# AdaLN layer on 8 cores: the modulation's first rows in fp32 pieces between the tiles of x, the key and query weights as cast loads behind them, seven buffers of x, and the first sums on TensorE

## The diff under test

The modulation rows 1 and 0 are loaded by SyncE as sixteen fp32 pieces of 128 by 1024, one behind each tile of x, into four buffers, and VectorE copies each to bf16 (`cast`). The cast loads of keys and queries start once four pieces are copied. x has seven buffers in the first sequence and three in the second. The stores of zeros and the load of the constants move from tile 4 to tile 17. The first sequence's column sums are products with a column of ones, added up in two banks of PSUM (`u_sum`), copied out by ScalarE before `gram_rest`, and turned into a column (`u_col`); the second sequence's stay sums on VectorE. Key and query rows move from tiles 6 and 7 of the second sequence to 2 and 3, the products `gk` from two per tile from tile 8 on to one per tile from 4 and two from 12.

```diff
--- before.py
+++ after.py
@@ -65,8 +65,17 @@
-ROWS_AT = (5, 6, 7)
-G_K = 8
+ROWS_AT = (2, 3)
+GK_AT = (0,) * 4 + (1,) * 8 + (2,) * 4
+XB = [i % 7 for i in range(NT)] + [i % 3 for i in range(NT)]
+XBP = [max([j for j in range(i) if XB[j] == XB[i]], default=-1) for i in range(NU)]
+XBN = [XB[:i + 1].count(XB[i]) for i in range(NU)]
+NCK = 2 * NCHUNK
 NE = NT + 1
@@ -133,7 +142,6 @@
     WM3 = at("WM3", [128, NCHUNK, HID], BF16, 3 * W16)
-    WM7 = at("WM7", [128, NCHUNK, HID], BF16, 7 * W16)
     WM0 = at("WM0", [128, NCHUNK, HID], BF16, 0)
     SC = NEXP * W16
@@ -144,7 +152,10 @@
     HR = at("HR", [128, NT, HID], BF16, SC)
     WM4 = [at(f"WM4{i}", [128, NCHUNK, HID], BF16, SC + W16 * i) for i in range(2)]
-    xb = [at(f"xb{i}", [128, HID], F32, 2 * W16 + 4096 * i) for i in range(3)]
+    xb = ([at(f"xb{i}", [128, HID], F32, 2 * W16 + 4096 * i) for i in range(3)]
+          + [at(f"xb{i + 3}", [128, HID], F32, 7 * W16 + 4096 * i) for i in range(4)])
+    ck = [at(f"ck{i}", [128, HID], F32, 6 * W16 + 4096 * i) for i in range(4)]
     hg = [at(f"hg{i}", [128, HID], BF16, SC + 2048 * i) for i in range(NHG)]
     hgT = [at(f"hgT{i}", [128, NCHUNK, 128], BF16, SC + 16384 + 2048 * i) for i in range(3)]
@@ -168,6 +179,8 @@
     ysb += [at(f"ysb{i}", [128, HID], F32, RE + 4096 * (i - 1)) for i in range(1, NYS)]
     A0 = at("A0", [128, NCHUNK, HID], BF16, RE)
+    WM1 = at("WM1", [128, NCHUNK, HID], BF16, RE)
     AK = [A0, WK]
@@ -191,8 +204,8 @@
     ucolb = at("ucolb", [128, NCHUNK], BF16, RE + 24256)
     nid = at("nid", [128, HID], BF16, RE + 20480)
-    zero = at("zero", [128, HID], F32, SC + 16384)
-    zerob = at("zerob", [128, HID], BF16, SC + 20480)
+    zerob = at("zerob", [128, HID], BF16, RE + 16384)
+    zero = zerob.bitcast(F32)
     top = RE + 18432
...
@@ -393,30 +408,41 @@
     def pe(t):
         def mod_first(j):
-            W, ps = ((WM3, psG), (WM7, psC[:, 512:1024]))[j]
-            t.wait_ge(d_wm[j], 16)
+            W, ps = ((WM3, psG), (WM1, psC[:, 512:1024]))[j]
+            t.wait_ge(v_ck, NCHUNK * (2 - j))
             for c in range(NCHUNK):
                 for k in range(NCHUNK):
                     m = t.matmul(ps[:, 2 * c:2 * c + 2], W[:, k, 128 * c:128 * c + 128],
                                  csil[:, k, :], start=(k == 0), stop=(k == NCHUNK - 1))
             m.then_inc(t_md, 1)
-        def u_row(n):
-            ps = psR[n]
-            if n == 0:
-                t.wait_ge(v_cs, 2)
-            else:
-                t.wait_ge(s_g, GE + 3)
-            t.wait_ge(v_sm, 5 * n + 2)
+        def u_sum(u):
+            for h in range(2):
+                m = t.matmul(psR[0][h][0:1, :], onesb[:, 0:1], halves(HR[:, u, :])[h],
+                             start=(u == 0), stop=(u == NT - 1))
+            if u == NT - 1:
+                m.then_inc(t_r, 1)
+        def u_col():
             for k in range(NCHUNK):
-                m = t.matmul(ps[k // 4][0:1, 128 * (k % 4):128 * (k % 4) + 128],
+                m = t.matmul(psC[:, 640 + k:641 + k], urow[0][0:1, 128 * k:128 * k + 128],
+                             onesb[0:1, 0:1], start=True, stop=True)
+            m.then_inc(t_uc, 1)
+        def u_row():
+            t.wait_ge(s_g, GE + 3)
+            t.wait_ge(v_sm, 5)
+            for k in range(NCHUNK):
+                m = t.matmul(psR[1][k // 4][0:1, 128 * (k % 4):128 * (k % 4) + 128],
                              ucolb[:, k:k + 1], id128[:], start=True, stop=True)
             m.then_inc(t_r, 1)
         def k_rows(n):
-            t.wait_ge(v_sm, 5 * n + 5)
+            t.wait_ge(v_sm, 5 * n + 3)
             if n == 0:
                 t.wait_ge(d_wk, 16)
             t.wait_ge(s_r, 6 * n + 2)
@@ -516,7 +542,9 @@
             us = range(4 * c, 4 * c + 4)
             if c == 0:
-                if n:
+                if n == 0:
+                    t.wait_ge(s_r, 2)
+                else:
                     t.wait_ge(s_t, 2 * NCHUNK)
                     t.wait_ge(v_mid, 1)
             for u in us:
@@ -755,35 +783,40 @@
             return ev, nxt
         t.wait_ge(s_sil, 1)
+        t.wait_ge(v_one, 1)
         for i in range(NT):
             turn(i)
             gram_first(i)
+            u_sum(i)
         for c in range(4):
             gram_rest(0, c)
         t.wait_ge(s_g, GE)
         mod_first(1)
         mod_first(0)
+        u_col()
+        a = 0
         for w in range(NT):
             turn(NT + w)
             if w < NCHUNK - 1:
                 gram_turn(0, w)
             if w in ROWS_AT:
-                (u_row, k_rows, q_row)[ROWS_AT.index(w)](0)
-            a = 2 * (w - G_K)
-            if a >= 0:
+                (k_rows, q_row)[ROWS_AT.index(w)](0)
+            if GK_AT[w] >= 1:
                 gk(0, a)
-            if a >= 1:
+                if a:
+                    energy(0, a - 1)
+                a += 1
+            gram_first(NT + w)
+            if GK_AT[w] >= 2:
+                gk(0, a)
                 energy(0, a - 1)
-            gram_first(NT + w)
-            if a >= 0:
-                gk(0, a + 1)
-                energy(0, a)
+                a += 1
         energy(0, NT - 1)
         energy_rows(0)
         for c in range(4):
             gram_rest(1, c)
             if c == 0:
-                u_row(1)
+                u_row()
             elif c == 1:
                 mid_sel(0)
                 k_rows(1)
@@ -854,41 +887,49 @@
         def by_channel():
             for j, (to, ps) in enumerate(((scol, psG), (ccol, psC[:, 512:1024]))):
-                v.wait_ge(t_md, 2)
+                v.wait_ge(t_uc, 1)
                 v.tensor_scalar_add(to, ps[:, 0:16].rearrange("p (k n) -> p k n", n=N_SEQ),
                                     float(j)).then_inc(v_cs, 1)
-        def tile_sums(i):
-            n, u = divmod(i, NT)
-            v.wait_ge(s_T, i + 1)
-            if n and u == 0:
-                v.wait_ge(v_sm, 1)
+        def tile_sums(u):
+            v.wait_ge(s_T, NT + u + 1)
             v.reduce_sum(usum[:, :, u:u + 1],
-                         H1T[n][u // 8][:, :, 128 * (u % 8):128 * (u % 8) + 128],
+                         H1T[1][u // 8][:, :, 128 * (u % 8):128 * (u % 8) + 128],
                          axis=AX.X).then_inc(v_u, 1)
-        def sums(n):
-            b = 5 * n
-            v.wait_ge(v_u, NT * (n + 1))
+        def sums_first():
             v.wait_ge(v_cs, 2)
-            if n == 0:
-                v.wait_ge(v_one, 4)
-            else:
-                v.wait_ge(t_r, 3)
+            v.wait_ge(v_one, 3)
+            v.tensor_copy(scw[:, :, 32], scol[:, :, 0]).then_inc(v_sm, 1)
+            v.tensor_tensor(wcol, psC[:, 640:648], ccol[:, :, 0], ALU.mult).then_inc(v_sm, 1)
+            v.wait_ge(v_sm, 2)
+            v.scalar_tensor_tensor(scw[:, :, 64], scol[:, :, 0], float(SEQ), wcol,
+                                   ALU.mult, ALU.add).then_inc(v_sm, 1)
+        def sums_second():
+            v.wait_ge(v_u, NT)
             v.reduce_sum(ucol, usum, axis=AX.X).then_inc(v_sm, 1)
-            v.wait_ge(v_sm, b + 1)
+            v.wait_ge(v_sm, 4)
             v.tensor_copy(ucolb, ucol).then_inc(v_sm, 1)
-            v.tensor_tensor(wcol, ucol, ccol[:, :, n], ALU.mult).then_inc(v_sm, 1)
-            v.tensor_copy(scw[:, :, 32], scol[:, :, n]).then_inc(v_sm, 1)
-            v.wait_ge(v_sm, b + 3)
-            v.scalar_tensor_tensor(scw[:, :, 64], scol[:, :, n], float(SEQ), wcol,
+            v.tensor_tensor(wcol, ucol, ccol[:, :, 1], ALU.mult).then_inc(v_sm, 1)
+            v.wait_ge(t_r, 3)
+            v.tensor_copy(scw[:, :, 32], scol[:, :, 1]).then_inc(v_sm, 1)
+            v.wait_ge(v_sm, 6)
+            v.scalar_tensor_tensor(scw[:, :, 64], scol[:, :, 1], float(SEQ), wcol,
                                    ALU.mult, ALU.add).then_inc(v_sm, 1)
+        def cast(c):
+            j, k = divmod(c, NCHUNK)
+            v.wait_ge(d_ck[c % 4], 16 * (c // 4 + 1))
+            v.tensor_copy((WM1, WM3)[j][:, k, :], ck[c % 4]).then_inc(v_ck, 1)
         def key_weights(n):
             if n == 0:
                 v.wait_ge(d_wk, 16)
+                v.wait_ge(v_cs, 2)
             else:
                 v.wait_ge(t_r, 5)
@@ -900,7 +941,8 @@
             if h == 0 and k == 0:
                 v.wait_ge(s_T, NT * (n + 1))
-                v.wait_ge(v_u, NT * (n + 1))
+                if n:
+                    v.wait_ge(v_u, NT)
             a = H1T[n][h][:, k, :]
             v.tensor_scalar(a, a, ccol[:, k, n:n + 1], scol[:, k, n:n + 1],
                             ALU.mult, ALU.add).then_inc(v_hm, 1)
...
@@ -1228,7 +1272,6 @@
                                    gb2[n], ALU.mult, ALU.mult).then_inc(v_y, 1)
         v.memset(onesb, 1.0).then_inc(v_one, 1)
-        v.memset(zero, 0.0).then_inc(v_one, 1)
         v.memset(zerob, 0.0).then_inc(v_one, 1)
         v.memset(scw, 0.0).then_inc(v_one, 1)
         v.memset(nid, 0.0).then_inc(v_nid, 1)
@@ -1240,17 +1283,19 @@
             ln_stats(i)
```

(80 more changed lines are left out.)

## What the kernel has to compute

```python
mod = (_silu(L0_c) @ L0_wmod).reshape(L0_c.shape[0], 6, 1, -1)
sa, ca, ga, sb, cb, gb = (mod[:, 0], mod[:, 1], mod[:, 2], mod[:, 3], mod[:, 4], mod[:, 5])
h = _layernorm(x, axis=-1) * (1 + ca) + sa
# attention: N, S, HID = 16, 2048, 1024; 16 heads of 64
q = (h @ Wq).reshape(N, S, HEADS, HEAD_DIM)      # k, v likewise; then (N, HEADS, S, HEAD_DIM)
energy = jnp.einsum('nahd,nbhd->nab', q, k)
attention = jax.nn.softmax(energy / np.sqrt(HEAD_DIM), axis=2)
out = jnp.einsum('nab,nbsd->nasd', attention, v)
x = x + ga * (out.reshape(N, S, HID) @ Wo + bo)   # ga, gb: kept at least 0.25 from zero
h = _layernorm(x, axis=-1) * (1 + cb) + sb
x = x + gb * ffn(h)                               # gate, top 2 of 8 experts, weighted sum
```

## The kernel as it stood

| what | value |
|---|---|
| time, median of 3 runs | 1088.46 us (1088.04 to 1090.97) |
| the profiled execution, its own time | 1092.05 us |
| its span on the slowest core | 1090.5 us |
| spans of the 8 cores | 1076.7 to 1090.5 us |
| TensorE busy | 904.7 us (83%) |
| VectorE, ScalarE busy | 426.0, 506.0 us |
| chain that ended last: TensorE, DMA | 60%, 21% of the span |
| of it, waits for a tile of x in the first layer norm | 6% |

### Profiler output for the unedited kernel

One profiled execution on the slowest core, in us unless ns is written; L12 is line 12 of the kernel. 1 busy time (PEld: TensorE's weight loads), 2 busy tenths in 40 slices (PEclk: granted clock), 3 DMA queues, 4 the chain that ended last, 5 costly groups with the idle time before them and its releaser, 6 DMA issues.

```text
span 1090.5 us, 17276 instructions; the slowest of 8 cores (1076.7 to 1090.5 us)
## 1 busy us (share of the span) xinstructions
PE 904.7 (83%) x5456; PEld 435.5 (40%) x5456; DVE 426.0 (39%) x812; ACT 506.0 (46%) x1032; POOL 220.6 (20%) x184
## 2 busy tenths in 40 slices
PE   2346849999989989999967865698989999998995
PEld 1223534444534434444425333353434444443442
DVE  4348364312332482434486544632222222222221
ACT  3236355432316625565532325255645665665562
POOL 2000000000000000000000200234545555455542
PEclk9666879998989999999988986799999999999998
DMA  9995362136556599744699891356988989888987
GB/s 195 208 212 133 67 155 70 39 47 98 89 88 126 78 173 210 244 147 152 172 231 230 246 264 58 67 108 117 178 159 159 165 159 186 156 152 168 159 146 130
DMA packets 58475, 161.97 MB, mean 149 GB/s; under 512 B 7436, under 2 KB 7436, under 8 KB 58392
## 3 DMA queue, kind: packets, MB, share of 16 engines
q0 software_dynamic: 37616, 99.21, 54.7%
q1 hardware_dynamic: 20776, 61.67, 17.2%
HBM read 131.06 MB, written 67.64 MB: 182 GB/s over the span
## 4 chain that ended last, share of the span: by engine, by line
PE 60%; DMA 21%; DVE 7%; issue 5%; ACT 5%; another core or an unknown queue 1%; POOL 0%; DVEq 0%; ACTq 0%; POOLq 0%; SPq 0%
PE psA L747 10%; PE psB L747 8%; DMA xb<-x 6%; PE psC L563 5%; PE psC L634 5%; DMA out<-ysb,idx 5%; DMA xo<-x 4%; DMA out<-xo 3%; PE psA L651 3%; PE psB L651 3%; PE psA L634 2%; PE psB L634 2%; PE psA L500 2%; DMA hg<-h2scr,idx 2%; ACT hgT L1468 2%
## 5 line engine op out<-in xcount | busy, mean ns | idle before, releaser
L1503 POOL DMA_INDIRECT out<-ysb,idx x78 | 123.1, 1578 | 232.0 <-DMA out<-ysb,idx 107.6
L1468 ACT ACTIVATE hgT<-psC,shift,scale 128x128 bf16<-128x128 bf16 x312 | 113.0, 469 | 103.7 <-PE psC L727 84.9
L747 PE MATMUL psA<-EXP,hgT 128*128 x624 | 150.6, 397 | 5.5 <-issue 4.0
L1468 ACT ACTIVATE hgT<-psT,shift,scale 128x128 bf16<-128x128 bf16 x312 | 113.1, 470 | 77.5 <-PE psT L727 68.6
L747 PE MATMUL psB<-EXP,hgT 128*128 x624 | 142.7, 382 | 7.2 <-ACT hgT L1468 5.8
L1227 DVE SCALAR_TENSOR_TENSOR ysb<-psA,wsl,gb 128x1024 f32<-128x1024 f32 x39 | 50.1, 1284 | 142.5 <-PE psA L752 129.6
L1227 DVE SCALAR_TENSOR_TENSOR ysb<-psB,wsl,gb 128x1024 f32<-128x1024 f32 x39 | 50.1, 1284 | 140.8 <-PE psB L752 103.1
L747 PEld LDWEIGHTS psA<-EXP,hgT 128*128 128x128 bf16 x624 | 62.1, 102 | 77.6 <-issue 18.0
L747 PEld LDWEIGHTS psB<-EXP,hgT 128*128 128x128 bf16 x624 | 60.1, 98 | 73.6 <-issue 10.6
L1489 POOL DMA_INDIRECT hg<-h2scr,idx x78 | 77.3, 991 | 21.0 <-issue 19.4
L490 PE MATMUL psT<-id,HR 128*128 128x128 bf16 x256 | 25.5, 260 | 63.2 <-ACT H1T L1329 48.4
(11 more groups left out here) (253 smaller groups left out, 1348.6 us busy)
## 6 DMA issues: line engine op xcount, KB each, us to landing
xb<-x SPq DMA_DIRECT2D x32, 512.0 KB, 4.4
xo<-x SPq DMA_DIRECT2D x32, 512.0 KB, 9.0
EXP<-expw POOLq DMA_DIRECT2D x8, 2048.0 KB, 30.4
out<-xo SPq DMA_DIRECT2D x32, 512.0 KB, 8.4
WM<-wmod POOLq DMA_DIRECT2D x6, 2048.0 KB, 29.0
h2scr<-h2b SPq DMA_DIRECT2D x32, 256.0 KB
WK<-wk POOLq DMA_DIRECT2D x1, 2048.0 KB, 65.1
WQ<-wq POOLq DMA_DIRECT2D x1, 2048.0 KB, 81.2
```

The costliest lines, as they stand in the source:

```text
L747: t.matmul(halves(y)[h], hgT[i % 3][:, k, :], pieces[w][0], start=(k == 0), stop=False)
L1468: m = s.activation(hgT[i % 3][:, k, :], psH[i % 2][:, 128 * k:128 * k + 128], AF.Identity, bias=shift[:, k, n:n + 1], scale=scale[:, k, n: ...
L1503: g.indirect_dma_start(dout[n], bass.IndirectOffsetOnAxis(idx[n][:, j:j + 1], 0), ysb[i % NYS], None, compute_op=ALU.add).then_inc(d_y[n], 16)
```

## On the chip

The kernel now needs 0.82% less time.

The changed kernel takes 1080.81 us against 1088.28 us (medians). The ratio is 0.9918, 95% interval 0.9896 to 0.9941, so it is 0.8% faster.

What follows compares the result with a forecast made beforehand. Up to about 105 us the DMA engines, not TensorE, were taken as the bound. Terms of -8 (DMA work), -3 (seven buffers), +1.5 (row of sums) and -3 (order) gave about -12 us: 1077 us, range 1067 to 1086.

Steps and rivals of the forecast that it cites:

- That removes 8 us: Ahead of the first sequence's last tile: DMA work falls from 90 to 82 us, with two casts and later zero stores.
- perhaps 3 us: Between 80 and 100 us: seven buffers let x queue up, saving perhaps 3 of the 7 idle us.
- about 1.5 us with TensorE idle: Before the rest of the Gram product: ScalarE must first copy out the first row of sums, costing about 1.5 us.
- VectorE swaps a 1.2 us sum per tile for a copy of like size.: On VectorE, per tile of x: a 1.2 us sum gives way to a similar copy; no change in time.
- Most of the 10.37 us wait: Second sequence, three buffers: a tile still meets the cast load of row 3, so most of the 10.37 us stays.
- some 3 us: TensorE's idle 6.3 and 10.5 us from 120 and 140 us: rows and key products moved four tiles forward fill some 3.
- The later stages only shift.: Stages after the early stretch: started by events, so they were expected only to shift in time.
- The way to a slower kernel: Pieces queued ahead of x delay the last eight tiles about 2 us each, keys land late: 1100 us; slower 0.06.

## Looking back

### Why the prediction was right in its time and wrong in its terms

I forecast 1077 us, 1067 to 1086, and faster with 0.86. Measured were 1080.8 us; the forecast gain was 11.5 us, the measured one 7.5. The forecast added up 8 us for less work of the DMA engines ahead of the first sequence's last tile, 3 us for the seven buffers and 3 us for the new order, less 1.5 us for the new column sums on TensorE.

**The main cause.** The kernel is faster because of the order of the work on the first sequence: TensorE's key and query rows now stand where it waited for tiles of x, the scaling of the keys stands earlier on VectorE, and the products that follow (`gk`) start four tiles earlier, one per tile at first. With this order alone put into the old kernel it took 0.9907 of the old time (0.9874 to 0.9941); with the old order put back into the changed kernel it took 1.0009 (0.9986 to 1.0032). The stretch concerned, from the last product of the modulation to the energy rows, shrank from 105.9 to 95.6 us.

- *Fewer transfers: "That removes 8 us", and "perhaps 3 us" from seven buffers of x.* The step that failed. (By the prediction's own figures 6 of the 8 us came from the stores of zeros moved away and only 2 from splitting the loads.) The tiles did come earlier: the last tile of the first sequence had its statistics at 89.4 us, 6.4 us earlier, against 11 forecast. But I took the arrival of x for the start of the next stage. Tile 15 is finished only after the statistics of tile 16, and tile 16's buffer was the one that tile 14 had just left, so its load came late and ScalarE idled 4.96 us. The next stage, the rest of the Gram product, began 1.2 us later than before: 4.2 us went to the late load of tile 16, 1.4 to the row of sums and about 2.0 to TensorE's half clock. With the three buffers of the second sequence turned, so that tile 16 goes into the one that tile 9 had left, it began 7.2 us earlier than in the changed kernel, and the kernel took 0.9841 of the old time.
- *Copying the new row of sums ahead of the rest of the Gram product costs "about 1.5 us with TensorE idle".* Right. From the statistics of tile 16 to the rest of the Gram product it was 7.0 us before and 8.4 with the buffers turned. In the changed kernel it was 10.4, since TensorE came out of its wait at half clock, which I had not counted.
- *"VectorE swaps a 1.2 us sum per tile for a copy of like size."* Wrong in size: a copy of a 128 by 1024 piece takes 0.68 us, and tiles that are there follow each other every 2.8 us, not 3.4. It could matter only for the last two tiles, some 1.2 us of the 6.4 (an estimate from these two paces); before them loads set the pace.
- *"Most of the 10.37 us wait" for a tile of x "stays", and moved work fills "some 3 us" of it.* That transfer stayed about as long (9.7 us on the changed kernel's slowest core), but I counted a third of what the order gives. The early order was worth 9.2 us of the stretch (104.8 to 95.6 us): 5.8 for rows and key weights, 3.4 for the products, and the 3.4 did not come from filled waits: at tiles 4 to 6 TensorE idles 4.8 us with the products there or without. Of the waits I had read those at the start of the stretch only, not the second wait (3.93 us, with the scaling of the keys ahead of it) nor what the half clock behind each wait costs.
- *"The later stages only shift."* Right: 8.1 us earlier at the energy rows, 8.4 at the last expert product.
- *The way to a slower kernel*, pieces ahead of x holding back each tile: the holding back is there. Between tiles 7 and 12 the changed kernel takes 7.5 us from tile to tile and the kernel before 5.7 (core 5), near the 2 us that I had put on it. But tile 7 had come 12.5 us earlier than before, and tile 15 was still earlier. Which of the buffers and the held-back cast loads gave that lead was not tested.

So the total held by luck, because two errors of opposite sign met: 11 us expected of loads and buffers that gave nothing, and 3 us expected of the order that gave 8 to 9 (105.9 to 97.5 us in the old kernel, 104.8 to 95.6 in the changed one).

That does not make the loads, buffers and sums worthless. With the buffers turned the kernel took 0.9841 of the old time (0.9810 to 0.9872), against 0.9907 (0.9874 to 0.9941) for the order alone. What each of the three is worth was not tested.

On half clock: a product of 512 columns started every 0.43 us behind the long waits and every 0.22 us otherwise, the 1.2 and 2.4 GHz levels. The Trainium skill, page "TensorE: Matmul & The Clock Gate", section "Wait — 56ns, not 53.3ns?", gives 426.7 and 215.7 ns for it; the traces agree.

The Trainium skill, page "DMA: Bandwidth & Descriptors", section "SWDGE vs HWDGE vs iDMA", says that a cast during the transfer is to be had only from loads that GpSimd issues. Both kernels keep to that, and no run here tries a cast load from another engine: the pieces that SyncE loads arrive as fp32 and cost VectorE sixteen copies of 0.68 us.

### What to carry to other kernels

When loads get faster, follow the semaphores from the last tile to the next stage: what must the engine that finishes it do first, and whose buffer does that need? Where one rotation of buffers ends and a shorter one begins, begin with the buffer that has been free longest. Before speeding up a wait, look for independent work of the waiting engine that can move into it; here an order of instructions gave what sixteen split loads and four more buffers did not give until the first tile of the second sequence had a free buffer.

### What was not expected of the hardware

The price of a wait on TensorE did not end with it. Behind 6.39 us of idling, the two products into psA of the next tile take 1.06 us in all, and 0.60 where no such wait lies ahead; sixteen row products took 6.1 us behind the 3.93 us wait and 3.5 us in the changed kernel. In the stretch from the modulation's last product to the energy rows this was at most 3 of the 10 us gained: busy time fell from 86.1 to 83.0 us, some 0.6 us of it for the 8 products of the column sums that are gone from there. And the two queues kept their price per MB although the load on them was shared out quite differently: 3.2 us of all 16 DMA engines for a MB of plain loads, and 6.5 to 6.9 us for a MB that is written by a cast load, which reads 2 MB.
